# K of the first and last tile of pass 2 by units of two feature chunks and 256 tokens, in a layer of linear attention and channel mix on eight cores

## Chip, cores and metric

The kernel runs on the 8 cores of one Trainium2 chip, one batch item of 8192 tokens by 1024 features on each, with no traffic between cores. The metric is the device time of the slowest core in microseconds (us). TensorE is called PE here, VectorE DVE, ScalarE ACT, GpSimd POOL, and SP is the engine that issues most DMAs.

## The reference, cut to what matters

Two residual blocks follow each other. The first is linear attention with 16 heads, the second a gated square-ReLU mix with a shift by one token; each reads a layer norm and adds a layer norm of its result.

```python
x = x + LN(attn(LN(x)))
# attn: qp = relu(q @ rw) + EPS; out = (qp @ kv) / (qp . ksum + EPS); out @ Wo
h = LN(x)
xr = mu_r * h + (1 - mu_r) * h_prev      # h_prev: h one token earlier
xk = mu_k * h + (1 - mu_k) * h_prev
r = sigmoid(xr @ W_r)
k_act = square(relu(xk @ W_k))
x = x + LN(r * (k_act @ W_v))
```

## The kernel before

Pass 1 (the first 540 us of the span) goes once over the tokens and sums up the keys and values. Pass 2 then goes over NT = 16 tiles of 512 tokens. The change is in pass 2 alone, and there in tile 0 and tile 15.

The names in pass 2: O is the attention output (`o_b`), V is `k_act @ W_v` of the tile before (`v_b`), Q is the query of the tile after (`q_b`), K is `xk @ W_k` (`k_b`), N is the norm of the next tile's query (`n_b`), R is `xr @ W_r` (`r_b`). PE works each tile in the order O, V, Q, K with an N after each chunk of K, R. Tile 0 has no V, tile 15 has neither Q nor N, and V of tile 15 is the last work of PE. O, V and R are 4 groups of 16 matmuls of 512 columns (`big`, L300, one group for each 128 tokens), Q and K are 8 chunks of 8 matmuls of 512 columns (L424, L559): one chunk makes 128 output features of all 512 tokens. N is one matmul a chunk (L431).

PSUM has eight banks. O, V and R share four of them in two pairs. Q, K and N take turns in banks 4, 5 and 6, so each chunk waits until the one that held its bank has been evicted:

```python
b = 4 + (2 * c + 2) % 3              # k_b
n_chunk(i, c, 4 + (2 * c + 3) % 3)   # n_b, waits for kr of chunk c - 1
```

K's operand `xk` and R's operand `xr` live in the buffer RV (RV2), the previous-token difference is made in place of `xr` by `d_of` (L901), then DVE makes `xk` from it (`xk_of` L918 over 512 tokens, or in tiles 0 and 15 `xk_half` L929 over the first and the second 256 tokens) and after that overwrites it with `xr` (`xr_of` L938). `xk_half` of the first half counts on the semaphore xk0, that of the second half on xk. In the kernel before, K's first chunk waits for xk, thus for both halves.

The evictions: `kr_of` (L947, DVE) takes the ReLU of a K chunk out of PSUM into `kact` (in the buffer RW1), `ks_of` (L952, DVE) squares it, `q_out` (L1118, ACT) takes Q out, `n_out` (L1129 and L1132, ACT) takes N out as a reciprocal, `q_norm` (L831, DVE) multiplies the query by it. N of chunk c waits for kr of chunk c - 1, whose bank it takes. `f_of` (L887, DVE) takes V out, `sq_f` (L1175, L1178, L1185, ACT) centres and squares it, `rstd_f` (L1193, L1197) makes its scale, and `out_of` (L909, DVE) makes the output that SP stores. `y_out` (L856), `x2_of` (L863) and `h2_of` (L873) are DVE's work on O, and SP transposes the result into `h2T`.

Each engine runs one program, in the order in which the code calls these functions; there is no scheduler. In tiles 0 and 15, after the second `xk_half`, DVE does (tile 15: `f_of` of two V groups, then) all eight `xr_of`, the copy of one token column (L1003), and only then the `kr_of` of K. POOL scales the query input of the tile after next (`h1_scale`, L1293); in tile 0 it waits for all eight `ks_of`.

Of the kernel before, what the change touches and what calls it, by code (L numbers as in the profile page):

```python
# [9 lines left out]
AF = mybir.ActivationFunctionType  # L10
OP = mybir.AluOpType
# [3 lines left out]
NCH = 8  # L15
# [27 lines left out]
def build_program(S, NT):  # L43
# [80 lines left out]
    with ExitStack() as ctx:  # L124
# [103 lines left out]
        def bank(b):  # L228
            return PS[:, b * 512:(b + 1) * 512]
# [13 lines left out]
        def staging(n):  # L243

            if n < 8:
                return stg[:, n, :], sem["wst%d" % n], 16
            return boB[:, :], sem["wstB"], 16 * (n - 7)

        def centred(n):

# [23 lines left out]
        def tensor(pe):  # L274
# [265 lines left out]
                q_chunk(i, c, 4 + c % 3)  # L540

            def k_b(i, c):
                if c == 0:
                    pe.wait_ge(sem["xk"], 8 * (i + 1))
                    if i == 0:
                        pe.wait_ge(sem["wfl"], 64)
                if i + 1 < NT:
                    if c < 2:
                        pe.wait_ge(sem["qr"], 8 * (i + 1) + 6 + 2 * c)
                    else:  # L550
                        pe.wait_ge(sem["nl"], 8 * (i + 1) + c - 1)
                elif c >= 3:
                    pe.wait_ge(sem["kr"], 8 * i + c - 2)
                else:
                    pe.wait_ge(sem["nl"], 8 * (i + 1))
                    pe.wait_ge(sem["kr"], 8 * i)
                b = 4 + (2 * c + 2) % 3
                for kd in range(NCH):
                    ins = pe.matmul(bank(b), WF[:, kd, c * 128:(c + 1) * 128],  # L559
                                    xk[:, kd, :],  # L560
                                    start=(kd == 0), stop=(kd == NCH - 1))
                ins.then_inc(sem["pkf"], 1)
# [48 lines left out]
        def vector(v):  # L611
# [302 lines left out]
            def xk_of(i, c):  # L914
                v.wait_ge(sem["dd"], 4 * (i + 1))
                if c == 0 and i > 0:
                    v.wait_ge(sem["pkf"], 8 * i)
                v.scalar_tensor_tensor(xk[:, c, :], xr[:, c, :],  # L918
                                       mukc[:, c:c + 1], h2T[:, c, 15:15 + TT],
                                       OP.mult, OP.add  # L920
                                       ).then_inc(sem["xk"], 1)
# [21 lines left out]
            def kr_of(i, c):  # L943
                v.wait_ge(sem["pkf"], 8 * i + c + 1)
                if i > 0 and c == 0:
                    v.wait_ge(sem["pvf"], 4 * i)
                v.tensor_scalar(kact[:, c, :], bank(4 + (2 * c + 2) % 3),  # L947
                                0.0, None, OP.max).then_inc(sem["kr"], 1)

            def ks_of(i, c):  # L950
                v.wait_ge(sem["kr"], 8 * i + c + 1)
                v.tensor_tensor(kact[:, c, :], kact[:, c, :], kact[:, c, :],  # L952
                                OP.mult).then_inc(sem["ks"], 1)

            for i in range(NT):
                y_out(i, 0)
                y_out(i, 1)
                x2_of(i, 0)
                y_out(i, 2)
                x2_of(i, 1)  # L960
                h2_of(i, 0)
                y_out(i, 3)
                x2_of(i, 2)
                h2_of(i, 1)
                if 0 < i < NT - 1:
                    f_of(i - 1, 0)
                    x2_of(i, 3)
                    h2_of(i, 2)
                    f_of(i - 1, 1)
                    d_of(i, 0)  # L970
                    h2_of(i, 3)
                    f_of(i - 1, 2)
                    d_of(i, 1)
                    f_of(i - 1, 3)
                    d_of(i, 2)
                    d_of(i, 3)
                else:
                    x2_of(i, 3)
                    h2_of(i, 2)
                    if i > 0:  # L980
                        f_of(i - 1, 0)
                    d_of(i, 0)
                    h2_of(i, 3)
                    if i > 0:
                        f_of(i - 1, 1)
                    d_of(i, 1)
                    for c in range(NCH):
                        xk_half(i, c, 0)
                    d_of(i, 2)
                    d_of(i, 3)  # L990
                for c in range(NCH):
                    if 0 < i < NT - 1:
                        xk_of(i, c)
                    else:
                        xk_half(i, c, 1)
                if i == NT - 1:
                    f_of(i - 1, 2)
                    f_of(i - 1, 3)
                for c in range(NCH):
                    xr_of(i, c)  # L1000
                v.wait_ge(sem["xk"], 8 * (i + 1))
                v.wait_ge(sem["xr"], 8 * (i + 1))
                v.tensor_copy(h2T[:, :, 15:16], h2T[:, :, 15 + TT:16 + TT]  # L1003
                              ).then_inc(sem["hcol"], 1)
                for c in range(NCH):
                    kr_of(i, c)
                    if c > 0:
                        ks_of(i, c - 1)
                        if i + 1 < NT:
                            q_norm(i + 1, c - 1)  # L1010
                if i + 1 < NT:
                    q_norm(i + 1, 7)
                ks_of(i, 7)
                if i > 0:
                    for s in range(NSUB):
                        out_of(i - 1, s)
# [7 lines left out]
        def scalar(sc):  # L1024
# [146 lines left out]
            def sq_f(i, s):  # L1171
# [11 lines left out]
                else:  # L1183
# [2 lines left out]
                              accum_out=ssf[:, n:n + 1]  # L1186
                              ).then_inc(sem["sqf"], 1)

            def rstd_f(i, p):
                n = 2 * i + p  # L1190
                sl = slice(2 * n, 2 * n + 2)
                sc.wait_ge(sem["sqf"], 2 * n + 2)
                sc.activation(rsf[:, sl], ssf[:, sl], AF.Ln,  # L1193
                              scale=1.0 / D, bias=lneps[:, 0:1]
                              ).then_inc(sem["lnf"], 1)
                sc.wait_ge(sem["lnf"], n + 1)
                sc.activation(rsf[:, sl], rsf[:, sl], AF.Exp,  # L1197
                              scale=-0.5).then_inc(sem["rsf"], 1)

            for i in range(NT):  # L1200
# [12 lines left out]
                if i == 0:  # L1213
                    for c in range(2, NCH):
                        q_out(1, c, 4 + c % 3)
                elif i + 1 < NT:
                    sq_f(i - 1, 0)
                    sq_f(i - 1, 1)
                    for c in range(NCH):
                        q_out(i + 1, c, 4 + c % 3)  # L1220
                        if c in (1, 3):
                            sq_f(i - 1, 2 + c // 2)
                else:
                    for s in range(NSUB):
                        sq_f(i - 1, s)
                if i > 0:
                    rstd_f(i - 1, 0)
                    rstd_f(i - 1, 1)
# [298 lines left out]
```

## Time and profile before

| | us |
|---|---|
| median of 3 runs | 1713.71 (1713.06 to 1812.26) |
| profiled execution | 1722.74 |
| span of its slowest core (core 1) | 1720.9 |
| spans of the eight cores | 1688.9 to 1720.9 |
| PE busy on that core | 1633.4, 95% of the span |
| DVE busy | 1135.8, 66% |
| ACT busy | 856.0, 50% |

All times in the rows are of core 1, from the start of its span. Matmuls are pipelined: in a row of the timeline the next group starts some 0.16 us before the end that the row gives, so that the distance between two starts is the cost of a group, not its duration.

### The profile page before, as it was taken

To read this page: it belongs to the slowest core of one execution; us is meant where nothing else is said; L and a number is where in the kernel's file an instruction comes from. 1 tells how busy PE (TensorE), PEld (TensorE's weight loads), DVE (VectorE), ACT (ScalarE), POOL (GpSimd) and SP (SyncE) were. 2 spreads that over 40 slices of the span, in tenths; PEclk is the share of its full clock that TensorE was granted. 3 is DMA by queue.
4 is the path that set the end of the run, shared out by engine and by line. 5 is a ranking of instruction groups with operands and counts; after the bars stand their busy time and mean duration, and the time that the engine had idled before them with its cause. 6 is when DMAs were issued, how large, how long until landed. Compare 5 with 4: busy or idle time off the path is not lost.

```text
span 1720.9 us, 25479 instructions; the slowest of 8 cores (1688.9 to 1720.9 us)
## 1 busy us (share of the span) xinstructions
PE 1633.4 (95%) x7548; PEld 738.1 (43%) x7548; DVE 1135.8 (66%) x1784; ACT 856.0 (50%) x1485; POOL 333.2 (19%) x286
## 2 busy tenths in 40 slices
PE   4897998999999899999999999999999999999986
PEld 2343443444444344444444444444444444444433
DVE  5854675766655858567686676856768567685683
ACT  3322311221203557566575675756757557575553
POOL 1422332433353210120101201012010120101000
PEclk9898999999999999999999999999999999999998
DMA  9755455695539702442424423244232442324212
GB/s 247 170 121 105 149 123 129 179 117 134 80 57 165 130 13 44 129 121 41 127 44 129 127 41 121 44 129 128 41 120 44 129 128 42 120 43 123 98 26 98
DMA packets 123381, 178.64 MB, mean 104 GB/s; under 512 B 81008, under 2 KB 81008, under 8 KB 123248
## 3 DMA queue, kind: packets, MB, share of 16 engines
q1 hardware_dynamic: 109536, 134.56, 26.8%
q0 software_dynamic: 13712, 42.47, 16.0%
q8 instruction: 64, 1.05, 0.3%
q14 instruction: 69, 0.57, 0.1%
HBM read 168.58 MB, written 33.59 MB: 117 GB/s over the span
## 4 chain that ended last, share of the span: by engine, by line
PE 81%; DMA 8%; DVE 5%; issue 3%; ACT 2%; SPq 1%; DVEq 0%; POOL 0%; ACTq 0%; POOLq 0%
PE PS L300 37%; PE PS L559 12%; PE PS L424 12%; PE PS L331 9%; PE PS L317 8%; DMA RX<-x 6%; PE PS L431 2%; DMA RT<-xt 1%; DVE RYF L686 1%; DVE bst L644 1%; DVE RV L938 1%; ACT junk L1159 1%; SPq L1392 0%; SPq L1378 0%; DVE RWO L618 0%
## 5 line engine op out<-in xcount | busy, mean ns | idle before, releaser
L559 PE MATMUL PS<-RV,RST 128*128 128x512 bf16 x1024 | 245.0, 384 | 8.4 <-DVE RV L929 8.1
L317 PE MATMUL PS<-RW,RT 128*128 128x512 bf16 x1024 | 250.9, 392 | 1.5 <-DMA RT<-xt 1.4
L300 PE MATMUL PS<-RST,RV 128*128 128x512 bf16 x1024 | 232.0, 389 | 0.0
L856 DVE TENSOR_TENSOR RYF<-PS,boB 128x1024 f32<-128x1024 f32 x64 | 78.4, 1225 | 222.2 <-PE PS L300 220.0
L300 PE MATMUL PS<-RWC,RW 128*128 128x512 bf16 x1024 | 223.8, 379 | 0.7 <-DVE RYF L887 0.7
L300 PE MATMUL PS<-RWO,RT 128*128 128x512 bf16 x1008 | 222.9, 382 | 0.0
L424 PE MATMUL PS<-RT,RWQ 128*128 128x512 bf16 x960 | 210.8, 379 | 0.9 <-DVE RV L710 0.9
L1278 POOL TENSOR_TENSOR RKA<-RKA,RYF 128x512 f32<-128x512 f32 x128 | 147.8, 1155 | 317.4 <-DVE RYF L695 317.4
L1293 POOL TENSOR_TENSOR RT<-RT,rB 128x1024 bf16<-128x1024 bf16 x60 | 126.3, 2130 | 326.9 <-DVE RYF L909 282.3
L559 PEld LDWEIGHTS PS<-RV,RST 128*128 128x128 bf16 x1024 | 101.0, 99 | 132.7 <-issue 15.1
L317 PEld LDWEIGHTS PS<-RW,RT 128*128 128x128 bf16 x1024 | 102.2, 100 | 128.1 <-issue 21.0
L300 PEld LDWEIGHTS PS<-RST,RV 128*128 128x128 bf16 x1024 | 102.0, 100 | 126.3 <-issue 23.4
L300 PEld LDWEIGHTS PS<-RWC,RW 128*128 128x128 bf16 x1024 | 100.2, 98 | 121.7 <-issue 1.2
L300 PEld LDWEIGHTS PS<-RWO,RT 128*128 128x128 bf16 x1008 | 99.5, 99 | 121.9 <-issue 12.0
L1260 POOL DMA_DIRECT2D RT<-xt x62 | 34.6, 561 | 564.7 <-PE PS L424 543.2
L424 PEld LDWEIGHTS PS<-RT,RWQ 128*128 128x128 bf16 x960 | 93.7, 98 | 113.6 <-issue 1.0
L686 DVE SCALAR_TENSOR_TENSOR RYF<-PS,rstd,RKB 128x512 bf16<-128x512 f32 x128 | 95.7, 748 | 70.1 <-PE PS L317 67.9
L1238 ACT ACTIVATE RW<-PS 128x1024 bf16<-128x1024 f32 x64 | 65.6, 1025 | 147.1 <-PE PS L300 147.1
L947 DVE TENSOR_SCALAR RW<-PS 128x512 bf16<-128x512 f32 x128 | 88.4, 692 | 74.8 <-PE PS L559 74.8
L331 PE MATMUL PS<-RYF,RWC 128*128 128x512 bf16 x512 | 124.2, 387 | 7.9 <-DVE RST L710 7.3
L331 PE MATMUL PS<-RYF,RV 128*128 128x512 bf16 x512 | 124.5, 387 | 7.3 <-DVE RYF L695 7.3
L644 DVE BATCH_NORM_STATS2 bst<-RX 128x6 f32<-128x512 f32 x128 | 81.7, 679 | 67.7 <-DMA RX<-x 67.7
(121 smaller groups left out, 1957.3 us busy)
## 6 DMA issues: line engine op xcount, KB each, us to landing
RX<-x SPq DMA_DIRECT2D x128, 512.0 KB, 7.3
out<-RYF SPq DMA_DIRECT2D x64, 512.0 KB, 6.1
RT<-xt POOLq DMA_DIRECT2D x62, 512.0 KB, 7.8
RST<-wkT SPq DMA_DIRECT2D x8, 512.0 KB, 17.0
boB<-wqT SPq DMA_DIRECT2D x8, 512.0 KB, 4.4
boB<-wo SPq DMA_DIRECT2D x8, 512.0 KB, 4.7
rB<-rsd SPq DMA_DIRECT2D x16, 256.0 KB, 3.2
RX<-wv POOLq DMA_DIRECT2D x4, 512.0 KB, 6.7
```

The costliest lines, as they stand in the source:

```text
L300: ins = pe.matmul(p[:, half * 512:(half + 1) * 512], lhs(kd), rhs(kd, half), start=(kd == 0), stop=(kd == NCH - 1))
L317: ins = pe.matmul(p, XT[j % 3][:, kd, i * 128:(i + 1) * 128], WP[:, kd, sl], start=(kd == 0), stop=(kd == NCH - 1))
L331: ins = pe.matmul(p, H[s // 2 % 2][:, t, d * 128:(d + 1) * 128], KP[:, t, sl], start=(t == 0), stop=(t == GS - 1))
L424: ins = pe.matmul(bank(b), WQ[:, kd, c * 128:(c + 1) * 128], (h1T1 if i == 1 else h1T)[:, kd, :], start=(kd == 0), stop=(kd == NCH - 1))
L559: ins = pe.matmul(bank(b), WF[:, kd, c * 128:(c + 1) * 128], xk[:, kd, :], start=(kd == 0), stop=(kd == NCH - 1))
L644: v.bn_stats(bst[:, u % 4, h, :], xslot(u)[:, 512 * h:512 * h + 512]).then_inc(sem["bst"], 1)
L686: v.scalar_tensor_tensor(KP[:, t, sl], bank(bank_no("K", k)), rstd[:, u:u + 1], bkB[:, sl], OP.mult, OP.add).then_inc(sem["kst"], 1)
L856: v.tensor_tensor(YF[:, s % 2, :], pair(s % 2), boB[:, :], OP.add).then_inc(sem["ye"], 1)
L947: v.tensor_scalar(kact[:, c, :], bank(4 + (2 * c + 2) % 3), 0.0, None, OP.max).then_inc(sem["kr"], 1)
L1238: sc.activation(rr[:, s, :], pair(s % 2), AF.Sigmoid).then_inc(sem["sg"], 1)
L1278: g.tensor_tensor(kac[:, sl], kac[:, sl], KP[:, k % 8, sl], OP.add).then_inc(sem["kacc"], 1)
L1293: g.tensor_tensor(buf[:, sl, :], buf[:, sl, :], rB[:, :].unsqueeze(1).broadcast_to([128, 2, TT]), OP.mult).then_inc(sem["h1s"], 1)
```

## The change

In tiles 0 and 15 (`halved`), K is no longer made in chunks of 128 features by 512 tokens but in eight units of 256 features by 256 tokens: units 0 to 3 are all features of the first 256 tokens, units 4 to 7 those of the second. A unit is 16 matmuls of 256 columns and fills one bank. Unit 0 waits for xk0 and unit 4 for xk. The orders around it change too: in tile 0, DVE's `kr_of`, `xr_of` and `q_norm` are mixed, and `ks_of` follows at the end; in tile 15, ACT makes `kr_of` by an activation, between the `sq_f` of V, and DVE only the squares. Tiles 1 to 14 keep their order.

The diff:

```diff
--- before.py
+++ after.py
@@ -246,6 +246,17 @@
                 return stg[:, n, :], sem["wst%d" % n], 16
             return boB[:, :], sem["wstB"], 16 * (n - 7)
 
+        def halved(i):
+
+            return i == 0 or i == NT - 1
+
+        def kunit(i, c):
+
+            if halved(i):
+                h, b = c // 4, 2 * (c % 4)
+                return kact[:, b:b + 2, 256 * h:256 * h + 256]
+            return kact[:, c, :]
+
         def centred(n):
 
             return wc[:, n, :] if n < 8 else junk[:, 0, :]
@@ -540,10 +551,15 @@
                 q_chunk(i, c, 4 + c % 3)
 
             def k_b(i, c):
-                if c == 0:
+                if halved(i):
+                    if c == 0:
+                        pe.wait_ge(sem["xk0"], 8 if i == 0 else 16)
+                    if c == 4:
+                        pe.wait_ge(sem["xk"], 8 * (i + 1))
+                elif c == 0:
                     pe.wait_ge(sem["xk"], 8 * (i + 1))
-                    if i == 0:
-                        pe.wait_ge(sem["wfl"], 64)
+                if c == 0 and i == 0:
+                    pe.wait_ge(sem["wfl"], 64)
                 if i + 1 < NT:
                     if c < 2:
                         pe.wait_ge(sem["qr"], 8 * (i + 1) + 6 + 2 * c)
@@ -555,6 +571,19 @@
                     pe.wait_ge(sem["nl"], 8 * (i + 1))
                     pe.wait_ge(sem["kr"], 8 * i)
                 b = 4 + (2 * c + 2) % 3
+                if halved(i):
+
+                    sl = slice(256 * (c // 4), 256 * (c // 4) + 256)
+                    for j in range(2):
+                        e = 2 * (c % 4) + j
+                        for kd in range(NCH):
+                            ins = pe.matmul(
+                                bank(b)[:, 256 * j:256 * j + 256],
+                                WF[:, kd, e * 128:(e + 1) * 128],
+                                xk[:, kd, sl],
+                                start=(kd == 0), stop=(kd == NCH - 1))
+                    ins.then_inc(sem["pkf"], 1)
+                    return
                 for kd in range(NCH):
                     ins = pe.matmul(bank(b), WF[:, kd, c * 128:(c + 1) * 128],
                                     xk[:, kd, :],
@@ -944,13 +973,16 @@
                 v.wait_ge(sem["pkf"], 8 * i + c + 1)
                 if i > 0 and c == 0:
                     v.wait_ge(sem["pvf"], 4 * i)
-                v.tensor_scalar(kact[:, c, :], bank(4 + (2 * c + 2) % 3),
+                p = bank(4 + (2 * c + 2) % 3)
+                if halved(i):
+                    p = p.rearrange("p (j t) -> p j t", j=2)
+                v.tensor_scalar(kunit(i, c), p,
                                 0.0, None, OP.max).then_inc(sem["kr"], 1)
 
             def ks_of(i, c):
                 v.wait_ge(sem["kr"], 8 * i + c + 1)
-                v.tensor_tensor(kact[:, c, :], kact[:, c, :], kact[:, c, :],
-                                OP.mult).then_inc(sem["ks"], 1)
+                a = kunit(i, c)
+                v.tensor_tensor(a, a, a, OP.mult).then_inc(sem["ks"], 1)
 
             for i in range(NT):
                 y_out(i, 0)
@@ -988,29 +1020,37 @@
                         xk_half(i, c, 0)
                     d_of(i, 2)
                     d_of(i, 3)
-                for c in range(NCH):
-                    if 0 < i < NT - 1:
-                        xk_of(i, c)
-                    else:
+                    for c in range(NCH):
                         xk_half(i, c, 1)
                 if i == NT - 1:
                     f_of(i - 1, 2)
                     f_of(i - 1, 3)
                 for c in range(NCH):
+                    if 0 < i < NT - 1:
+                        xk_of(i, c)
+                for c in range(NCH):
+                    if i == 0:
+                        kr_of(i, c)
                     xr_of(i, c)
+                    if i == 0 and c > 0:
+                        q_norm(1, c - 1)
+                if i == 0:
+                    q_norm(1, 7)
                 v.wait_ge(sem["xk"], 8 * (i + 1))
                 v.wait_ge(sem["xr"], 8 * (i + 1))
                 v.tensor_copy(h2T[:, :, 15:16], h2T[:, :, 15 + TT:16 + TT]
                               ).then_inc(sem["hcol"], 1)
-                for c in range(NCH):
-                    kr_of(i, c)
-                    if c > 0:
-                        ks_of(i, c - 1)
-                        if i + 1 < NT:
+                if 0 < i < NT - 1:
+                    for c in range(NCH):
+                        kr_of(i, c)
+                        if c > 0:
+                            ks_of(i, c - 1)
                             q_norm(i + 1, c - 1)
-                if i + 1 < NT:
                     q_norm(i + 1, 7)
-                ks_of(i, 7)
+                    ks_of(i, 7)
+                else:
+                    for c in range(NCH):
+                        ks_of(i, c)
                 if i > 0:
                     for s in range(NSUB):
                         out_of(i - 1, s)
@@ -1186,6 +1226,15 @@
                               accum_out=ssf[:, n:n + 1]
                               ).then_inc(sem["sqf"], 1)
 
+            def kr_of(i, c):
+                sc.wait_ge(sem["pkf"], 8 * i + c + 1)
+                if c == 0:
+                    sc.wait_ge(sem["pvf"], 4 * i)
+                sc.activation(kunit(i, c), bank(4 + (2 * c + 2) % 3
+                                                ).rearrange(
+                                  "p (j t) -> p j t", j=2), AF.Relu
+                              ).then_inc(sem["kr"], 1)
+
             def rstd_f(i, p):
                 n = 2 * i + p
                 sl = slice(2 * n, 2 * n + 2)
@@ -1221,8 +1270,12 @@
                         if c in (1, 3):
                             sq_f(i - 1, 2 + c // 2)
                 else:
-                    for s in range(NSUB):
-                        sq_f(i - 1, s)
+                    sq_f(i - 1, 0)
+                    sq_f(i - 1, 1)
+                    for c in range(NCH):
+                        kr_of(i, c)
+                        if c in (2, 4):
+                            sq_f(i - 1, 1 + c // 2)
                 if i > 0:
                     rstd_f(i - 1, 0)
                     rstd_f(i - 1, 1)
```

DVE in tile 0 of pass 2, kernel before: from the first `xk_half` (L929) over `d_of` (L901), the second `xk_half`, all `xr_of` (L938) and the column copy (L1003) to the first `kr_of` (L947), `ks_of` (L952) and `q_norm` (L831).

```order
L929 SCALAR_TENSOR_TENSOR RV2<-RV2,colsb,RT0 128x256 x8
L901 TENSOR_TENSOR RV2<-RT0 128x8x128 x2
L929 SCALAR_TENSOR_TENSOR RV2<-RV2,colsb,RT0 128x256 x8
L938 SCALAR_TENSOR_TENSOR RV2<-RV2,colsb,RT0 128x512 x8
L1003 COPY RT0<-RT0 128x8
L947 TENSOR_SCALAR RW1<-PS 128x512 x2
L952 TENSOR_TENSOR RW1<-RW1 128x512
L831 SCALAR_TENSOR_TENSOR RT2<-RT2,RKA 128x512
```

The same place now; `xk_half` is L958, `xr_of` L967, `kr_of` L979, `q_norm` L860, `ks_of` L985, the column copy L1041.

```order
L958 SCALAR_TENSOR_TENSOR RV2<-RV2,colsb,RT0 128x256 x8
L979 TENSOR_SCALAR RW1<-PS 128x2x256
L967 SCALAR_TENSOR_TENSOR RV2<-RV2,colsb,RT0 128x512
L979 TENSOR_SCALAR RW1<-PS 128x2x256
L967 SCALAR_TENSOR_TENSOR RV2<-RV2,colsb,RT0 128x512
L860 SCALAR_TENSOR_TENSOR RT2<-RT2,RKA 128x512
...
L860 SCALAR_TENSOR_TENSOR RT2<-RT2,RKA 128x512 x2
L1041 COPY RT0<-RT0 128x8
L985 TENSOR_TENSOR RW1<-RW1 128x2x256 x8
```

The first eviction of K stood behind eight `xr_of` and stands ahead of them now; the last `xr_of`, which R waits for, stands behind the last eviction.

ACT in tile 15, kernel before: the second `sq_f` (L1175, L1178, L1185), then the two that follow, up to `rstd_f` (L1193).

```order
L1175 ACTIVATE mnf<-xsum 128x1
L1178 ACTIVATE RYF<-RYF,mnf 128x1024
L1185 ACTIVATE junk,ssf<-RYF 128x1024
L1175 ACTIVATE mnf<-xsum 128x1
L1178 ACTIVATE RYF<-RYF,mnf 128x1024
L1185 ACTIVATE junk,ssf<-RYF 128x1024
L1193 ACTIVATE ssf<-ssf,lneps 128x2
```

The same place now, with the numbers that these lines have in the changed kernel; L1233 is ACT's `kr_of`.

```order
L1215 ACTIVATE mnf<-xsum 128x1
L1218 ACTIVATE RYF<-RYF,mnf 128x1024
L1225 ACTIVATE junk,ssf<-RYF 128x1024
L1233 ACTIVATE RW1<-PS 128x2x256 x3
L1215 ACTIVATE mnf<-xsum 128x1
L1218 ACTIVATE RYF<-RYF,mnf 128x1024
L1225 ACTIVATE junk,ssf<-RYF 128x1024
L1233 ACTIVATE RW1<-PS 128x2x256 x2
...
L1233 ACTIVATE RW1<-PS 128x2x256 x3
L1242 ACTIVATE ssf<-ssf,lneps 128x2
```

Eight evictions of K are new on ACT there: three ahead of the third `sq_f`, two ahead of the fourth, three behind it.

## Rows read from the trace of the kernel before

**Rows 1.** The page: its head, and the chain by engine.

```profile
span 1720.9 us, 25479 instructions; the slowest of 8 cores (1688.9 to 1720.9 us)
...
PE 81%; DMA 8%; DVE 5%; issue 3%; ACT 2%; SPq 1%; DVEq 0%; POOL 0%; ACTq 0%; POOLq 0%
```

**Rows 2.** The chain that ended last, after tile 0: start us, us, what.

```profile
614.74 41.44 PE PS L300 x192
656.18 13.81 PE PS L424 x64
```

**Rows 3.** Timeline of PE, tile 0: start, us, group, idle before and releaser.

```profile
587.34 5.34 PE L424 MATMUL PS<-RW,RWQ 128*128 128x512 bf16 x24 [0.50 <-ACT RT L1118]
596.52 3.31 PE L559 MATMUL PS<-RV,RST 128*128 128x512 bf16 x8 [3.84 <-DVE RV L929]
...
602.71 0.38 PE L431 MATMUL PS<-RT,RRW 128*128 128x512 bf16 x1 [0.94 <-DVE RW L947]
602.92 1.89 PE L559 MATMUL PS<-RV,RST 128*128 128x512 bf16 x8
604.65 0.38 PE L431 MATMUL PS<-RT,RRW 128*128 128x512 bf16 x1
...
614.58 2.75 PE L300 MATMUL PS<-RST,RV 128*128 128x512 bf16 x12
```

**Rows 4.** Timeline of DVE, tile 0.

```profile
588.32 3.26 DVE L929 SCALAR_TENSOR_TENSOR RV<-RV,colsb,RT 128x256 bf16<-128x256 bf16 x8
...
596.07 5.39 DVE L938 SCALAR_TENSOR_TENSOR RV<-RV,colsb,RT 128x512 bf16<-128x512 bf16 x8
...
601.67 1.29 DVE L947 TENSOR_SCALAR RW<-PS 128x512 bf16<-128x512 f32 x2
...
608.81 0.69 DVE L947 TENSOR_SCALAR RW<-PS 128x512 bf16<-128x512 f32 x1 [0.32 <-PE PS L559]
...
615.57 0.69 DVE L831 SCALAR_TENSOR_TENSOR RT<-RT,RKA 128x512 bf16<-128x512 bf16 x1
```

**Rows 5.** Timeline of ACT, tile 0: the last `q_out`.

```profile
592.77 0.69 ACT L1118 ACTIVATE RT<-PS,bqF 128x512 bf16<-128x512 f32 x1 [1.03 <-PE PS L424]
```

**Rows 6.** Timeline of POOL, tile 0.

```profile
617.77 8.43 POOL L1293 TENSOR_TENSOR RT<-RT,rB 128x1024 bf16<-128x1024 bf16 x4 [44.65 <-DVE RW L952]
```

**Rows 7.** Timeline of PE, tile 15.

```profile
1650.99 7.07 PE L300 MATMUL PS<-RWC,RW 128*128 128x512 bf16 x32 [0.70 <-DVE RYF L887]
1662.33 8.03 PE L559 MATMUL PS<-RV,RST 128*128 128x512 bf16 x24 [4.27 <-DVE RV L929]
1670.67 8.79 PE L559 MATMUL PS<-RV,RST 128*128 128x512 bf16 x40 [0.31 <-DVE RW L947]
1679.30 13.98 PE L300 MATMUL PS<-RST,RV 128*128 128x512 bf16 x64
```

**Rows 8.** Timeline of DVE, tile 15.

```profile
1654.12 3.26 DVE L929 SCALAR_TENSOR_TENSOR RV<-RV,colsb,RT 128x256 bf16<-128x256 bf16 x8 [0.18 <-DVE RV L901]
...
1664.17 5.39 DVE L938 SCALAR_TENSOR_TENSOR RV<-RV,colsb,RT 128x512 bf16<-128x512 bf16 x8
...
1696.98 1.23 DVE L887 SCALAR_TENSOR_TENSOR RYF<-PS,RW 128x1024 f32<-128x1024 f32 x1 [11.27 <-PE PS L300]
```

**Rows 9.** Timeline of ACT, tile 15: the third `sq_f` up to the start of the fourth.

```profile
1663.20 0.20 ACT L1175 ACTIVATE mnf<-xsum 128x1 f32<-128x1 f32 x1 [6.59 <-DVE RYF L887]
...
1665.85 0.19 ACT L1175 ACTIVATE mnf<-xsum 128x1 f32<-128x1 f32 x1
```

**Rows 10.** Windows, K's first chunk of tile 0: stretch, busy time of each engine, granted clock (PEclk), DMA share, GB/s.

```profile
596.50:599.70 3.20, 3.18 (x9) 1.13 (x10) 3.20 (x6) 0.00 (x0) 0.00 (x0) 0.54 0.00 0
```

**Rows 11.** Timeline of PE, end of pass 1: matmuls of 128 columns; and their weight loads' group.

```profile
525.95 0.61 PE L345 MATMUL PS<-RV,RX 128*128 128x128 bf16 x8
526.40 0.81 PE L331 MATMUL PS<-RYF,RWC 128*128 128x512 bf16 x3
...
L345 PEld LDWEIGHTS PS<-RV,RX x64: 95/98/98, 522.0 to 543.4; 128*128 128x128 bf16 x64
```

## The prediction

> **What bounds the kernel now.** I read the page first. Its chain gives PE 81% of the span [rows 1], so what can move the end is where PE stands still. The chain in order of time comes next: behind tile 0's K it is nothing but PE, 41.44 us of O, V and R and then 13.81 us of Q with no wait between [rows 2], and so on to tile 15. Other engines only matter in the few places where PE's timeline shows idle time, and in pass 2 these are the two K phases that the change touches.
>
> Tile 0 [rows 3]: Q ends in the array at about 592.52 (its last group started at 587.34 and 24 matmuls take 5.18). K starts at 596.52 after 3.84 us of idling, released by the last second-half `xk_half` (L929). Then N of chunk 1 waits another 0.94 for the first eviction (L947) and starts at 602.71. From there on nothing waits: chunk 1.73 (602.92 to 604.65), N about 0.21, so 1.94 a pair, and R starts at 614.58.
>
> Why that eviction was late is in DVE's timeline [rows 4]: eight `xr_of` from 596.07 to 601.47, then the copy, then `kr_of` at 601.67. So the slow first chunk of K (8 matmuls took 3.15 where 1.73 is usual; granted clock 0.54 in that stretch [rows 10], thus almost all of it at the lower level of 1.2 GHz after the idle time) costs nothing on top: the eviction was later still.
>
> Tile 15 [rows 7]: V of tile 14 ends at 1657.90 (1650.99 + 32 x 0.216). K starts at 1662.33 after 4.27 of idling, released by L929 again. Its first 24 matmuls run partly at the lower clock (8.03), 0.31 is waited for `kr_of`, the other 40 end at 1679.30, where R starts. The 0.31 shows that here too DVE, with `xr_of` until 1669.6 [rows 8], and not the clock sets R's start.
>
> **Tile 0, step by step.** DVE's work up to the second `xk_half` is untouched. The first halves are ready at 588.32 + 3.26 = 591.58 [rows 4], before Q ends, and the banks of units 0 and 1 are free once ACT has taken Q's last chunk out at 593.46 [rows 5], while unit 1 starts at about 594.5. So unit 0 starts at 592.52, 4.00 earlier. Its 16 matmuls of 256 columns cost what 8 of 512 cost, 1.73, if their weight loads stay hidden. No row has 256 columns. The nearest are 8 matmuls of 128 columns with eight different weights that took 526.40 - 525.95 = 0.45, or 56 ns each [rows 11], a quarter of 216 with almost nothing added. Hence 108 ns each.
>
> The path afterwards: unit 0 ends 594.25, N 0 594.46, unit 1 596.19. N 1 needs the first eviction. DVE can start that where `xr_of` started, 596.07, and it takes 0.69 (two of them 1.29, so 0.60 from start to start [rows 4]); N 1 starts at about 596.85 against 602.71, with a wait of 0.65. From there it is what stood between 602.71 and 614.58, seven N and six units, 11.87: unit 7 ends ahead of the last N at 596.85 + 11.87 - 0.21 = 608.51.
>
> Can DVE follow? Each round is now `kr_of` 0.60, `xr_of` 0.66 (5.39 for eight) and `q_norm` 0.60 (0.69 with the same overlap [rows 4]): 1.86 against PE's 1.94. It can, with 0.08 to spare; the squares (eight, some 0.34 each) wait until the end. A unit's N asks only for the eviction before last in time, so a lag of one round costs PE nothing. But R waits for the last `xr_of`, which stands behind the last `kr_of`: in the profile an eviction starts 0.28 after its chunk's last matmul has left the issue (608.53 to 608.81 by rows 3's spacing and [rows 4]), so `kr_of` 7 at 608.79, `xr_of` 7 at 609.39 to 610.14, R at 610.2. PE idles 1.4 us there, a new wait. Gain 614.58 - 610.2 = **4.4 us**. Its bounds: 5.8 if R waited for nothing (614.58 - 608.72), and 2.7 if each round of DVE held a wait as long as the 0.32 that it has there now [rows 4], for `n_out` say (2.18 against 1.94, seven rounds, 1.7). I take 4.4, since every term has a row of its shape but for the 3D access of `kr_of`. Hidden: the first POOL scaling (8.43) starts after the last square, 617.77 before [rows 6], about 614.4 now; Q needs it at 656.18 - 4.4 [rows 2], 30 us later. The column copy comes 10 us later than before, and is read in tile 1's transposes, whose input is made after O of tile 1.
>
> **Tile 15, step by step.** The first halves are ready at 1654.12 + 3.26 = 1657.4 [rows 8], and V ends 1657.90, so unit 0 starts there: 4.4 earlier, and with no idle time the clock should stay at 2.4 GHz. Units 0 to 2 find free banks. Unit 3 needs the first eviction. ACT is free from 1656.6 on and waits; its ReLU of 128x512 costs 0.69 [rows 5], so evictions 0, 1, 2 end at 1660.5, 1662.2 and 1664.0, each 0.8 behind its unit. Then a third `sq_f` of 2.65 (1663.20 to 1665.85 [rows 9]): until 1666.65, evictions 3 and 4 until 1667.85, the fourth `sq_f` until 1670.5, evictions 5 to 7 until 1672.6. Unit 6 starts at 1657.90 + 6 x 1.73 = 1668.3 and needs eviction 3 (1667.25); unit 7 at 1670.0 needs eviction 4 (1667.85). Both hold, by 1.0 and 2.2 us. Unit 4 needs the second halves, ready at 1661.9, and starts at 1664.8. So K ends at 1657.90 + 13.82 = 1671.72. `xr` is complete at 1669.6, since DVE's order up to there is unchanged; R starts at 1671.7. Gain 1679.30 - 1671.7 = **7.6 us**. Bounds: 7.6 above; below, 6.0 if another 2.65 of `sq_f` or its like came ahead of eviction 3, of which unit 6's margin of 1.0 takes up a part.
>
> Behind it: ACT's scales and the table load end at 1674.9 and R's first group at 1675.2, so the sigmoid is in time. DVE squares until 1673.1 and makes the outputs of tile 14 earlier by 7; the first `f_of` of tile 15 waits 11.27 for PE [rows 8], and not for stores. The tail behind V keeps its length.
>
> **Sum.** 4.4 + 7.6 = 12.0 us, from the profiled execution's 1722.74 to 1710.7. That execution lay 9 us above the median of the runs; an amount and not a share is saved, so 1713.71 - 12.0 = **1701.7 us**, a change of 0.7%.
>
> By the Trainium skill (TensorE: Matmul & The Clock Gate, "Back-to-back issue gap") a sustained stream of weight load and matmul pairs has some 81 ns a matmul at 128 columns, 25 over the gap without loads. This trace disagrees at the one place that it can show, 56 ns [rows 11]. With 25 ns on each of 256 matmuls the sum would be an estimated 5.6 us, and it is the second rival.
>
> **Rivals.**
> 1. *Slower: the weight loads come out from under the matmuls.* K now loads weights 256 times in the two tiles where it loaded them 128 times, each a load of 98 ns [rows 11], with half the streaming time to hide behind. Fully exposed a matmul costs 108 + 98 = 206. Tile 0: 592.52 + 8 x (3.30 + 0.22) = 620.7 against 614.58, 6.1 lost; tile 15: 1657.90 + 26.4 = 1684.3 against 1679.30, 5.0 lost. 1713.71 + 11.1 = 1724.8. It decides from 47 ns on, 12.0 over 256. Against it: the 128-column row, where the same load hides behind half the time again.
> 2. *Partly exposed.* A quarter of each load, 24.5 ns, gives 256 x 24.5 = 6.3 back: 1708.0. The same row speaks against it, but those are only 8 in a row.
> 3. *Tile 0's gain is given back later*, because something that ran beside the lost time (tile 1's input, transposes, stores) is now late: 1713.71 - 7.6 = 1706.1. For it: SP and POOL have waits of their own in tile 1. Against it: the 30 us of slack of POOL, and that no wait of PE shows behind tile 0.
> 4. *The orders do not fit*: DVE's rounds in tile 0 fall behind and ACT's squares hold a bank of K in tile 15, gain 2.7 + 6.0 = 8.7: 1705.0. For it: DVE's margin is only 0.08 a round, and `n_out` and `q_norm` wait for each other with two buffers.
>
> **How the numbers follow.** Forecast 0.74; rival 1 0.04, rival 2 0.07, rival 3 0.06, rival 4 0.09. The predicted time is that of the forecast, 1701.7. Low end: both upper bounds (5.8 + 7.6 = 13.4) give 1700.3, and medians of such runs differ by a few us, so 1697. High end: rivals 2 to 4 reach 1708.0, with the same few us 1710; only rival 1 and some of these are outside. About 2%, 34 us, is what a measurement of this kernel can tell from no change. All cases lie within it: faster by more 0.02, within 0.96, slower by more 0.02.
>
> **What would show it.** In the profile after: K's first unit of tile 0 starts where Q ends, its window at a granted clock near 1; units of 1.73; R of tile 0 released by the last `xr_of` after 1.4 us; in tile 15 no idle time of PE between V and K or in K, R 13.8 after K's start. Wrong would be units longer than 1.8, idle time of PE before N or a unit from the third on, or idle time in tiles 1 to 14 that before did not have.

## The result and the profile after

The changed kernel takes 1701.6 us in the median against 1713.4 before, a ratio of 0.9935 (95% interval 0.9916 to 0.9955), 11.8 us less. One of the four runs before was a slow one of 1812.26 us, and it moves that median; the ratio is that of the means of the fast runs, 1712.7 and 1701.6, which are 11.1 us apart (7.7 to 14.4 by the interval). The slowest core of its profiled execution has a span of 1700.2 us; it is core 5 here and was core 1 before, so lengths of stretches are compared and not positions in the span. The head of its page:

```profile
span 1700.2 us, 25737 instructions; the slowest of 8 cores (1680.7 to 1700.2 us)
```

PE in tile 0 (its timeline, which answers to [rows 3]; L580 is K, L442 is N, L311 with RST is R):

```profile
587.81 5.34 PE L435 MATMUL PS<-RW,RWQ 128*128 128x512 bf16 x24 [0.50 <-ACT RT L1158]
592.99 1.91 PE L580 MATMUL PS<-RV,RST 128*128 128x256 bf16 x16
594.74 0.38 PE L442 MATMUL PS<-RT,RRW 128*128 128x512 bf16 x1
...
597.50 0.38 PE L442 MATMUL PS<-RT,RRW 128*128 128x512 bf16 x1 [0.64 <-DVE RW L979]
597.71 1.91 PE L580 MATMUL PS<-RV,RST 128*128 128x256 bf16 x16
...
609.27 0.38 PE L442 MATMUL PS<-RT,RRW 128*128 128x512 bf16 x1
611.25 13.97 PE L311 MATMUL PS<-RST,RV 128*128 128x512 bf16 x64 [1.60 <-DVE RV L967]
```

K starts at the moment Q ends. A unit is 1.75 (592.99 to 594.74). N 1 waits 0.64 for the first eviction, nothing waits until the last N, and R waits 1.60 for the last `xr_of` (L967). From the end of Q (587.81 + 24 x 0.216 = 592.99) to R it is 18.26 us, where it was 22.06.

DVE there (timeline, answers to [rows 4]): the eight second halves, then `kr_of` and `xr_of` of the first round and of the last.

```profile
593.38 3.26 DVE L958 SCALAR_TENSOR_TENSOR RV<-RV,colsb,RT 128x256 bf16<-128x256 bf16 x8
596.56 0.68 DVE L979 TENSOR_SCALAR RW<-PS 128x512 bf16<-128x512 f32 x1
597.16 0.74 DVE L967 SCALAR_TENSOR_TENSOR RV<-RV,colsb,RT 128x512 bf16<-128x512 bf16 x1
...
609.54 0.69 DVE L979 TENSOR_SCALAR RW<-PS 128x512 bf16<-128x512 f32 x1
610.15 0.74 DVE L967 SCALAR_TENSOR_TENSOR RV<-RV,colsb,RT 128x512 bf16<-128x512 bf16 x1
```

Eviction 7 starts 0.27 behind N 7, `xr_of` 7 ends at 610.89, and R starts 0.36 after that.

PE in tile 15 (timeline, answers to [rows 7]):

```profile
1637.72 7.07 PE L311 MATMUL PS<-RWC,RW 128*128 128x512 bf16 x32 [0.67 <-DVE RYF L916]
1644.62 14.14 PE L580 MATMUL PS<-RV,RST 128*128 128x256 bf16 x128
1658.59 13.98 PE L311 MATMUL PS<-RST,RV 128*128 128x512 bf16 x64
```

No idle time is left between V, K and R: 13.97 us from the end of V to R, where it was 21.40. ACT there (timeline, answers to [rows 9]): three evictions (L1233), the third `sq_f`, two evictions, the fourth `sq_f`, three evictions, the last behind unit 7.

```profile
1650.12 0.60 ACT L1233 ACTIVATE RW<-PS 128x512 bf16<-128x512 f32 x1 [1.15 <-PE PS L580]
1650.61 0.20 ACT L1215 ACTIVATE mnf<-xsum 128x1 f32<-128x1 f32 x1
...
1653.25 1.07 ACT L1233 ACTIVATE RW<-PS 128x512 bf16<-128x512 f32 x2
...
1658.85 0.60 ACT L1233 ACTIVATE RW<-PS 128x512 bf16<-128x512 f32 x1 [0.93 <-PE PS L580]
```

The windows of K in tiles 0 and 15, and from R of tile 0 to R of tile 15 (stretch, then PE, PEld, DVE, ACT, POOL, granted clock, DMA share, GB/s; answers to [rows 10]):

```profile
592.99:609.27 16.28, 15.64 (x136) 13.20 (x135) 16.14 (x29) 9.91 (x15) 0.00 (x0) 1.00 0.00 1
1644.62:1658.59 13.97, 13.97 (x129) 12.53 (x128) 13.76 (x30) 8.52 (x15) 0.00 (x0) 1.00 0.01 2
...
611.25:1658.59 1047.34, 1046.67 (x4912) 480.53 (x4913) 719.40 (x1033) 671.58 (x1209) 132.42 (x82) 1.00 0.32 88
```

The same last stretch of the kernel before, on core 4 and on core 1:

```profile
592.47:1647.26 1054.79, 1048.53 (x4850) 474.58 (x4849) 723.03 (x1033) 671.23 (x1209) 132.45 (x82) 1.00 0.33 88
...
614.58:1679.30 1064.72, 1059.44 (x4849) 477.14 (x4848) 723.01 (x1033) 672.84 (x1209) 132.48 (x82) 0.99 0.32 87
```

Against core 4 the stretch from R to R is 7.45 us shorter, which is tile 15's 7.43 alone: tiles 1 to 14 give nothing back and add nothing. Core 1 had 9.9 us more in the same stretch than core 4, at a granted clock of 0.99 instead of 1.00. The change has no part in those; they are about what the profiled execution before, 1722.74, lay above its median.

### The profile page after: what moved, and what is told of

It is laid out like the page before. It is cut to its first block, busy times and chain, and to the rows that moved or that the text cites. A ratio compares the mean times of both kernels' runs of the same rounds, so it can differ in the third digit from the quotient of the medians.

```text
span 1700.2 us, 25737 instructions; the slowest of 8 cores (1680.7 to 1700.2 us)
## 1 busy us (share of the span) xinstructions
PE 1613.8 (95%) x7676; PEld 746.4 (44%) x7676; DVE 1128.8 (66%) x1776; ACT 858.4 (50%) x1493; POOL 333.0 (20%) x286
## 4 chain that ended last, share of the span: by engine, by line
PE 83%; DMA 7%; DVE 4%; issue 3%; ACT 2%; SPq 1%; DVEq 0%; POOL 0%; ACTq 0%; POOLq 0%
PE PS L311 37%; PE PS L435 12%; PE PS L588 11%; PE PS L328 10%; PE PS L342 9%; DMA RX<-x 5%; PE PS L442 1%; DMA RST<-wkT 1%; DVE RYF L715 1%; PE PS L580 1%; DVE bst L673 1%; ACT junk L1199 1%; DMA RX<-wv 0%; ACT junk L1185 0%; SPq L1431 0%
## 5 line engine op out<-in xcount | busy, mean ns | idle before, releaser
L328 PE MATMUL PS<-RW,RT 128*128 128x512 bf16 x1024 | 246.9, 387 | 0.2
L311 PE MATMUL PS<-RST,RV 128*128 128x512 bf16 x1024 | 223.6, 379 | 1.6 <-DVE RV L967 1.6
L311 PE MATMUL PS<-RWC,RW 128*128 128x512 bf16 x1024 | 223.8, 379 | 0.7 <-DVE RYF L916 0.7
L311 PE MATMUL PS<-RWO,RT 128*128 128x512 bf16 x1008 | 220.2, 379 | 0.0
L588 PE MATMUL PS<-RV,RST 128*128 128x512 bf16 x896 | 211.7, 379 | 0.0
L311 PEld LDWEIGHTS PS<-RST,RV 128*128 128x128 bf16 x1024 | 100.1, 98 | 122.3 <-issue 2.0
L311 PEld LDWEIGHTS PS<-RWC,RW 128*128 128x128 bf16 x1024 | 100.1, 98 | 121.8 <-issue 1.1
L311 PEld LDWEIGHTS PS<-RWO,RT 128*128 128x128 bf16 x1008 | 98.6, 98 | 118.9
L588 PEld LDWEIGHTS PS<-RV,RST 128*128 128x128 bf16 x896 | 87.7, 98 | 105.7
L979 DVE TENSOR_SCALAR RW<-PS 128x512 bf16<-128x512 f32 x120 | 83.0, 691 | 69.1 <-PE PS L588 69.1
```

Source lines behind the costliest of these rows:

```text
L311: ins = pe.matmul(p[:, half * 512:(half + 1) * 512], lhs(kd), rhs(kd, half), start=(kd == 0), stop=(kd == NCH - 1))
L328: ins = pe.matmul(p, XT[j % 3][:, kd, i * 128:(i + 1) * 128], WP[:, kd, sl], start=(kd == 0), stop=(kd == NCH - 1))
L588: ins = pe.matmul(bank(b), WF[:, kd, c * 128:(c + 1) * 128], xk[:, kd, :], start=(kd == 0), stop=(kd == NCH - 1))
L979: v.tensor_scalar(kunit(i, c), p, 0.0, None, OP.max).then_inc(sem["kr"], 1)
```

## The experiments

The cores of one profile already differ by 20 us in their spans, so each kernel is read by two stretches of PE: in tile 0 from the end of Q to the start of R, in tile 15 from the end of V to the start of R. (The end is the start of the last group plus its matmuls by 0.216; a matmul whose record is missing is counted in.) Smallest and largest of the eight cores of each profile:

| kernel | tile 0, Q to R | tile 15, V to R | time / before, 95% interval |
|---|---|---|---|
| before | 22.06 to 22.95 | 21.40 to 21.41 | |
| changed | 18.26 to 19.60 | 13.96 to 13.98 | 0.9935 (0.9916 to 0.9955) |
| tile 15 only | 22.07 to 25.09 | 13.96 to 13.98 | 0.9952 (0.9898 to 1.0006) |
| tile 0 only | 18.26 to 23.24 | 21.40 to 21.41 | 0.9978 (0.9915 to 1.0041) |
| units only | 23.45 to 24.07 | 23.86 to 24.12 | 1.0079 (1.0020 to 1.0137) |
| orders only | 22.78 to 24.63 | 19.54 to 21.15 | 0.9969 (0.9920 to 1.0018) |
| xr ahead | 16.50 to 17.08 | 13.97 to 13.98 | 0.9905 (0.9885 to 0.9925) |
| xr ahead, kr 0 early | 16.54 to 22.57 | 13.96 to 13.98 | 0.9918 (0.9901 to 0.9934) |
| 128 columns | 18.49 to 19.87 | 14.29 to 14.30 | 0.9931 (0.9914 to 0.9947) |
| DVE evicts in tile 15 | 18.26 to 19.13 | 17.71 to 17.72 | 0.9953 (0.9936 to 0.9970) |
| written-out order | 16.54 to 20.41 | 13.96 to 13.98 | 0.9929 (0.9915 to 0.9942) |
| changed, again | 18.25 to 21.56 | 13.96 to 13.98 | 0.9936 (0.9920 to 0.9952) |

Where tile 0's range is wide, single cores had `xk` of the first half late, so K waits for DVE ahead of its first unit; the small end is the undisturbed one. On such a core little of tile 0's gain is left (21.56 at the most with the full change, against 22.06 before).

In every kernel that makes K of tile 15 in units, the first row of R in tile 15 starts 0.21 us late on cores 2 and 4. That is a missing record and no time. On core 4 of the changed kernel, K, R and V:

```profile
1634.47 14.14 PE L580 MATMUL PS<-RV,RST 128*128 128x256 bf16 x128
1648.66 13.76 PE L311 MATMUL PS<-RST,RV 128*128 128x512 bf16 x62
1662.26 13.98 PE L311 MATMUL PS<-RWC,RW 128*128 128x512 bf16 x63
```

From the first row of R to V it is 13.60 us, where R's 64 matmuls take 13.81 on the other cores, and only 62 of them have a record. Counted back from V, R starts at 1648.45, 13.98 behind K's start. The table takes these two cores so.

**One tile alone.** Tile 15 only:

```diff
 def halved(i):
-    return i == 0 or i == NT - 1
+    return i == NT - 1
```

with DVE's order of tile 0 as before, and the other way round for tile 0 only.

> The change in tile 15 alone; tile 0 is as before. Theory (the two tiles are independent, each gains what its own K phase loses in PE idle time): from the end of V to the start of R in tile 15 it is 13.97 us as in the changed kernel, against 21.40 before; from the end of Q to R in tile 0 22.1 as before; the time falls by 7.4 us, 0.43%, to a ratio of 0.9957. Rival (part of what tile 0 saves is given back later, and tile 15 has more than its share): a fall of 9 us or more here. Rival (tile 15's gain is hidden behind stores or evictions of the tail): a fall under 5 us.

> The change in tile 0 alone; tile 15 is as before. Theory: from the end of Q to the start of R in tile 0 18.3 us against 22.1 before, from V to R in tile 15 21.40 as before; the time falls by 3.8 us, a ratio of 0.9978. Rival (the saving is given back in tiles 1 to 14): a fall under 2 us, and waits of PE in tile 1 that the kernel before doesn't have.

Each kernel shows one new stretch and one old one, to 0.01 us in the best core. The times agree with the expected 0.9957 and 0.9978, but their intervals are too wide to show either gain; the stretches do. The parts add up: 3.80 + 7.43 = 11.23 us, against 11.8 in the medians. From R to R it is 1054.78 us with tile 0 alone changed, on every core (1054.77 on one of them), as on core 4 before, so the rival that tile 0's gain is given back falls.

**Units alone, orders alone.** Units only keeps the new K on PE and puts DVE's and ACT's orders back:

```diff
-    if i == 0:
-        kr_of(i, c)
     xr_of(i, c)
...
-    if 0 < i < NT - 1:
     for c in range(NCH):
         kr_of(i, c)
...
-    kr_of(i, c)          # scalar
```

> The units of 256 features by 256 tokens and their waits in both tiles, but all orders of evictions and mixes as before (DVE makes all xr first, then kr and ks). Theory (the eviction decides, an earlier start of K alone is worth nothing): K starts 4.0 and 4.4 us earlier, but N 1 of tile 0 still waits for the first eviction at 602.4 of the old scale and unit 3 of tile 15 for that at 1670.5. The idle time only moves behind the second and third unit and is longer, over 6 us, so PE resumes at the lower clock and loses some 1.5 us in each tile: slower than before by 1 to 4 us, ratio 1.0005 to 1.0025. Rival (the start of K decides): a fall of 8 us or more, ratio 0.995.

PE of that kernel in tile 0 and tile 15 on core 7, its slowest (timeline), and the granted clock behind the two waits (windows):

```profile
590.82 1.91 PE L580 MATMUL PS<-RV,RST 128*128 128x256 bf16 x16
598.97 0.59 PE L442 MATMUL PS<-RT,RRW 128*128 128x512 bf16 x1 [6.24 <-DVE RW L979]
599.35 3.51 PE L580 MATMUL PS<-RV,RST 128*128 128x256 bf16 x16
...
1658.87 11.46 PE L580 MATMUL PS<-RV,RST 128*128 128x256 bf16 x80 [7.38 <-DVE RW L979]
```

```profile
598.97:602.70 3.73, 3.73 (x18) 2.60 (x19) 1.27 (x3) 1.32 (x2) 0.00 (x0) 0.51 0.02 4
...
1658.87:1661.00 2.13, 2.13 (x11) 1.47 (x12) 1.72 (x4) 0.17 (x1) 0.00 (x0) 0.50 0.00 0
```

K starts at once and PE then stands still for 6.24 and 7.38 us. Both stretches are longer than before, by 1.4 and by 2.5 us in the best cores. The time is longer too, by a ratio of 1.0079; the stretches account for 3.9 us or 0.0023 of it, which is near the low end of the interval. Half the clock after the wait is where the loss in the stretches comes from: the unit behind the wait takes 3.35 on this core instead of 1.75, and the N ahead of it 0.38 instead of 0.21. I had expected 1.5 in each tile; tile 15 lost more. An earlier start of K is worth nothing without the earlier eviction.

Orders only has `halved` return False, and nothing else.

> The orders of the changed kernel (kr, xr and q_norm mixed in tile 0, kr on ACT in tile 15), but K in chunks of 128 features by 512 tokens that wait for both halves of xk. Theory: K starts at 596.5 and 1662.3 of the old scale as before, its first chunks at the lower clock; no wait for an eviction follows, but R of tile 0 waits for the last xr. Tile 0: N 7 at 613.25, R at 614.95 against 614.58; tile 15: R at 1678.8 against 1679.3. Together within 1 us of before, ratio 0.9995 to 1.0005. Rival (the evictions alone bound the two phases and the units add nothing): a fall of 8 us or more.

K waits for both halves as before (3.85 and 4.27 us idle on its slowest core, core 5) and starts at 1.2 GHz (granted clock 0.52 and 0.50 in the first 3.1 us). Tile 0 is 0.7 longer in the best core, since R now waits for the last `xr_of` (1.60), and tile 15 0.25 to 1.9 shorter, by how soon the clock came back. The time's interval holds the theory and the rival; by the stretches the best core has 22.78 + 19.93 = 42.71 us in all against 43.46 before, 0.75 of the 11.2. So neither half of the change carries it: the early start needs an eviction to follow it, and the early eviction needs something to evict.

**Who evicts in tile 15.** ACT keeps its old order, and DVE does `kr_of` and `xr_of` in rounds in tile 15 as well:

```diff
-    if i == 0:
+    if i == 0 or i == NT - 1:
         kr_of(i, c)
     xr_of(i, c)
```

> The changed kernel, but in tile 15 DVE evicts K, in rounds of kr and xr as in tile 0, and ACT does its sq_f as before. Theory (ACT's part is worth what DVE's two f_of and the rounds cost): kr 0 can start only behind f_of at 1664.2 of the old scale, so unit 3 starts at 1664.9 and not 1663.1, and R waits for the last xr, 1.7 behind unit 7: from V to R 13.97 + 1.8 + 1.5 = 17.3 us, the time 3.3 us above the changed kernel. Rival (ACT and DVE are alike here, the units do it all): within 0.5 us of the changed kernel.

PE's timeline of tile 15 on core 3:

```profile
1642.79 8.89 PE L580 MATMUL PS<-RV,RST 128*128 128x256 bf16 x80 [1.70 <-DVE RW L979]
1653.40 13.97 PE L311 MATMUL PS<-RST,RV 128*128 128x512 bf16 x64 [1.72 <-DVE RV L967]
```

The two waits come where they were expected, 1.70 ahead of unit 3 and 1.72 ahead of R, and the stretch is 17.71 (17.3 expected). Against this order of DVE, ACT is worth 3.7 us, half of tile 15's gain. The wait ahead of R is of the kind that another order of DVE takes away in tile 0 (`xr` ahead, below); that was not tried in tile 15, so against a better order ACT may be worth less than 3.7.

**The cost of weight loads.** Each matmul of K in the two tiles is cut once more:

```diff
-    for j in range(2):
+    for j in range(4):
...
-        bank(b)[:, 256 * j:256 * j + 256],
+        bank(b)[:, 128 * j:128 * j + 128],
```

> The changed kernel with each matmul of K in tiles 0 and 15 cut into two of 128 columns, so 256 weight loads in each of the two tiles instead of 128. Theory (weight loads stay hidden, a matmul costs its columns and some 1.5 to 3 ns): the changed kernel's 128 matmuls take 13.97 us where 64 of 512 columns take 13.82, so one more matmul costs 1.2 to 2.5 ns, and 256 of them take 14.2 to 14.3 from V to R in tile 15; slower than the changed kernel by 0.5 us. Rival (the load of 98 ns comes out from under a matmul of 53 ns, 81 ns a matmul): 20.7 us from V to R, and tile 0 as much longer: 13 us slower than the changed kernel, as slow as before.

The window of K in tile 15:

```profile
1637.16:1651.46 14.30, 14.30 (x258) 14.29 (x256) 14.09 (x30) 8.52 (x15) 0.00 (x0) 1.00 0.01 2
```

256 matmuls take 14.29, 55.8 ns each, where 128 of twice the width take 13.97, 109.1 each, and 64 of 512 columns 13.81, 215.8 each. With the columns at 2.4 GHz (53.3, 106.7, 213.3) that leaves 2.4 to 2.5 ns a matmul in all three. Weight loads cost nothing beyond it. PEld is busy for 14.29 of the 14.30 us, but that isn't a limit that was met: the loads last 98 ns each in their records and come every 55.8 ns, so they overlap each other. What happens below 128 columns was not tried. The Trainium skill (TensorE: Matmul & The Clock Gate, "Back-to-back issue gap") has N / 2.4 + 2.5 ns for a matmul by itself, and these streams agree with it; its 81 ns for sustained pairs at 128 columns did not appear in 256 of them.

**The wait ahead of R.** In tile 0 each `xr_of` one round earlier:

```diff
+    kr_of(0, 0)
+    xr_of(0, 0)
+    xr_of(0, 1)
+    for c in range(1, NCH):
+        kr_of(0, c)
+        if c + 1 < NCH:
+            xr_of(0, c + 1)
+        q_norm(1, c - 1)
```

> The changed kernel, with each xr_of of tile 0 one round earlier: kr 0, xr 0, xr 1, then kr c, xr c + 1, q_norm c - 1. The same work in another order. Theory (R of tile 0 waits 1.60 us for xr 7 only because that stands behind kr 7): xr 7 is done before unit 7 ends, the wait of R goes, and from the end of Q to R it is 16.7 us against 18.3 of the changed kernel; 1.6 us faster than it, 13.0 under the kernel before. Rival (DVE has no room: kr 1 comes 0.66 later and PE waits for it instead): the 1.6 turns up as idle time before N 2 or unit 3, and the time is the changed kernel's.

PE's timeline at the end of K:

```profile
603.60 0.38 PE L442 MATMUL PS<-RT,RRW 128*128 128x512 bf16 x1
603.83 13.97 PE L311 MATMUL PS<-RST,RV 128*128 128x512 bf16 x64
```

R follows the last N with no wait, and the stretch is 16.50 us, 1.76 less. The remaining wait of 0.64 ahead of N 1 was the aim of the next two kernels. In the first, `kr_of` 0 stands behind the fourth second half:

```diff
     for c in range(NCH):
         xk_half(i, c, 1)
+        if i == 0 and c == 3:
+            kr_of(0, 0)
```

> As the one before, and the first kr_of of tile 0 stands inside the second halves of xk, behind the fourth. Theory (N 1 waits 0.64 for kr 0 only because DVE makes all second halves first): kr 0 ends at about 595.5 of the old scale, before unit 1 does, and N 1 waits for nothing; from Q to R 16.1 us, 2.2 us under the changed kernel. Rival: the first unit is not yet done when DVE reaches kr 0, DVE waits there, and the second halves and all that follow are late by that much; nothing won.

PE's timeline on core 1 of its profile:

```profile
579.77 1.91 PE L580 MATMUL PS<-RV,RST 128*128 128x256 bf16 x16
582.32 0.38 PE L442 MATMUL PS<-RT,RRW 128*128 128x512 bf16 x1 [0.64 <-DVE RW L979]
```

N 1 waits no more, but N 2 now waits the same 0.64, and the stretch stays at 16.54. Neither the theory nor the rival had that. N 2 needs `kr_of` 1, and ahead of that stands the same work of DVE in both orders (all second halves, `kr_of` 0, two `xr_of`): it starts 5.50 us behind K's start with `xr` ahead and 5.53 here. On core 7, where K started late, the rival's wait came too: DVE waited 1.04 for unit 0. I took the two `xr_of` ahead of `kr_of` 1 for the cause, and wrote the whole order out.

> The changed kernel with DVE's order in tile 0 written out: kr 0 inside the second halves of xk; then kr 1, xr 0, xr 1, kr 2, q_norm 0, xr 2, kr 3, q_norm 1, xr 3, kr 4, q_norm 2, xr 4, kr 5, q_norm 3, xr 5, xr 6, kr 6, xr 7, q_norm 4, kr 7, and the other q_norm. Theory (in the kernel with the early kr 0 the wait of 0.64 only moved from N 1 to N 2, since kr 1 stood behind two xr, and DVE never stood still until the last xr, so only another order and one q_norm less ahead of it helps): no wait of PE in tile 0's K, and from Q to R 15.7 to 15.9 us, against 16.5 of the kernels with xr ahead and 18.26 of the changed one; 2.4 us under the changed kernel. Rival (any such order moves the wait elsewhere): 16.5 again, with a wait before unit 7 for n_out, whose q_norm is late.

PE's timeline on core 5, an undisturbed one:

```profile
597.20 0.38 PE L442 MATMUL PS<-RT,RRW 128*128 128x512 bf16 x1
597.90 1.91 PE L580 MATMUL PS<-RV,RST 128*128 128x256 bf16 x16 [0.33 <-ACT RKA L1190]
...
601.61 0.38 PE L442 MATMUL PS<-RT,RRW 128*128 128x512 bf16 x1
602.14 1.91 PE L580 MATMUL PS<-RV,RST 128*128 128x256 bf16 x16
```

This theory fell, and the rival came in kind, at other units than it said: no N waits for an eviction, but units 4 and 6 start 0.49 and 0.32 later than the columns of the N ahead of them would allow, and the stretch is 16.54 again. Unit 4 waits for `n_out` 2 (L1190 on ACT, 597.07 to 597.76), and that had waited 1.86 for `q_norm` 0 on DVE; unit 6 waits for `n_out` 4, which ends at 601.99. Three orders end within 0.05 us of each other. The place of the wait is set by the order; that DVE's amount of work up to the last `xr_of` sets its size was not tried by itself.

> The changed kernel itself, on the same chip as the one before it. Theory: 18.26 us from Q to R in tile 0 and 13.97 from V to R in tile 15, R to R 1047.3, as in its first profile; the time 0.993 of the kernel before, and 2.4 us above the kernel with the written-out order. Rival (the first comparison was helped by chance): a ratio above 0.998.

The second profile of the changed kernel repeats the first, 18.25 and 13.96, and its ratio is 0.9936. On this chip it stood 0.7 us above the written-out order (1.7 by the stretches), inside both intervals. The best version is the one with `xr` ahead, 1.76 us under the changed kernel by its stretch; its ratio of 0.9905 (0.9885 to 0.9925) overlaps that of the changed kernel, so by the times alone the step is not shown.

## Why the prediction was right, and where it missed

The forecast was 1701.7 us, the measured median 1701.6. That they meet to 0.1 is luck: the amount was forecast as 12.0 and is 11.2 in the stretches (11.1 in the means, 11.8 in the medians). The forecast took its 12.0 from 1713.71, while the kernel before now stands at 1713.4 in the median and 1712.7 in the mean, and the two differences cancel. By the times alone (7.7 to 14.4 us) the fourth rival, 8.7, would still stand; what decides against it are the stretches and their waits. Step by step:

- *What bounds*: right. PE's two idle places held all that there was, and R to R shows nothing else moved.
- *The slow clock is no term of the sum*: right for the kernel before, whose R was set by DVE's order. In tile 15 the first 24 matmuls of K took 8.03 us on core 1 and 7.01 on core 2, where the clock came back sooner; there the wait for `kr_of` was 1.33 instead of 0.31, and from V to R it is 21.40 or 21.41 on all eight. Where the eviction came early and the start did not (orders only), the clock's return is what made the cores differ: on core 5 the first chunk of tile 0 took 3.20 and the second 1.72, on core 0 they took 3.36 and 2.81.
- *Tile 0, 4.4 us*: mis-sized, it is 3.80. The missing 0.6 lies in three terms. N 1 came 4.51 behind K's start and not 4.33, and R came 1.98 behind N 7 and not 1.69. In both I let PE go too soon after DVE's end, 0.09 (596.76 to 596.85) and 0.06 (610.14 to 610.2), while the rows have 0.26 (597.24 to 597.50) and 0.36 (610.89 to 611.25). The kernel before shows the same: its first eviction ended at 602.36 and N 1 started at 602.71 [rows 3, 4]. The third is 0.11 for six units of 1.75 instead of 1.73. (The upper bound of this term is 5.86 and not 5.8, 614.58 - 608.72; nothing hangs on it.)
- *The new wait ahead of R*: right in kind, 1.60 for 1.4, and shown by taking it away.
- *DVE's rounds keep up*: right. After N 1 no eviction holds PE; from the third on, each `kr_of` starts 0.27 behind its unit, as PE sets the pace of 1.96. Where DVE sets it, in the kernel with `xr` ahead, a round takes the 1.86 of the forecast (592.82 to 594.68 on core 1).
- *Tile 15, 7.6 us*: 7.43. The 0.15 is 128 matmuls with 2.5 ns each where there were 64. The evictions on ACT ended before their banks were needed; moving them back to DVE, in the one order that was tried, cost 3.7.
- *Weight loads*: right. The nearest row, 8 matmuls of 128 columns, spoke for the case, and 256 in a row confirmed it. The rival with 11 us of loss and the partial one have nothing in their favour.
- *Given back later* and *orders do not fit*: neither came. From R to R nothing is given back, and on the undisturbed cores no wait of PE showed but the two that the forecast had, ahead of N 1 and ahead of R. On cores 3 and 4 K did wait for its first halves, 0.60 and 0.54 us, which the forecast, read from core 1 alone, had as ready before Q ends.

## What to carry to other kernels

An early start and an early release are worth something only together: look for what is waited for second before counting the first wait as gained. When an operation is split by tokens so that it can start on the first half, put the eviction of its first result ahead of all work that only a later stage reads, and the last input of that later stage ahead of the last eviction. After a wait has been pushed from one place to the next in three orders, stop moving it and count the work of the engine behind it.

## What was not expected of the hardware

- From the end of a DVE instruction to the start of the PE work that waited for it, 0.26 to 0.36 us pass; on a path with two such handoffs that was most of the error in tile 0.
- The cost of a matmul over its columns is 2.4 to 2.5 ns at 128, 256 and 512 columns alike, with a fresh weight load each time.
- After 6.24 us of idle time PE ran at a granted clock of 0.51 for the next 3.73 us, and after 7.38 us at 0.50 for the next 4.63; after 0.64 and after 1.60 its units of 1.75 and its groups of R show full pace.
- The load of a 128x128 weight has a record of 98 ns, and at 128 columns one came every 55.8 ns, with the matmuls at the same 2.5 ns over their columns as at 512.
- On single cores the transposes of tile 0 landed late, and DVE waited for them, as in this row of DVE's timeline on core 7 of the kernel with `kr` 0 early:

```profile
577.17 0.81 DVE L902 TENSOR_SCALAR RKB<-RX,negm,mvt 128x1024 bf16<-128x1024 f32 x1 [5.32 <-DMA RT<-RKB]
```

There K starts some 4 us behind Q's end, although it waits for the first halves alone (22.57 in the table). Why they were late was not tried.
